# Transposing x for three of four token groups on VectorE, 32 x 32 blocks at a time, instead of on TensorE

## The diff under test

Group 0 stays as it was. For groups 1 to 3 TensorE makes no transposes of x. ScalarE normalizes x into `z_sb` (scale rstd, bias -mean x rstd, which VectorE computes as `nmr`), VectorE transposes `z_sb` into `xT_sb` with 16 operations a group, each on 32 source partitions and 32 target partitions with 16 blocks of 32 x 32, ScalarE rounds `xT_sb` into `xTh_sb` from SBUF, and VectorE subtracts from SBUF. The statistics of the next group now stand between the transposes and the subtraction, and the ctx_hi casts ahead of the transposes. `xT_sb` is laid out by sequence first. The weight chunks whose SBUF homes overlap `xT_sb` are loaded after the last subtraction.

```diff
--- before.py
+++ after.py
@@ -83,6 +83,8 @@
 FLAG_BANK = Z_BANKS[1]
 HD_BUFS = 3
 HALF = NT // 2
+SQ = 32
+TURNS = (P // SQ) ** 2
 
 
 def build(nc, x, ctxT, WhT, Wh, wg, wo, wffn, smalls, down_s, mask, out):
@@ -100,7 +102,7 @@
         wT_sb = at("wT_sb", 64 * KB, [H, B * S])
         ctx_sb = at("ctx_sb", 96 * KB, [H, NT])
         t_sb = at("t_sb", 112 * KB, [H, NT])
-        xT_sb = at("xT_sb", 120 * KB, [H, GB, S])
+        xT_sb = at("xT_sb", 120 * KB, [GB, H, S])
         xTh_sb = at("xTh_sb", 128 * KB, [H, GB, S], F32R)
         xTl_sb = at("xTl_sb", 136 * KB, [H, GB, S], F32R)
         wg_hi = at("wg_hi", 144 * KB, [H, H, P], F32R)
@@ -156,6 +158,7 @@
         ones = at("ones", top + 6.75 * KB, [P])
         carrier = at("carrier", top + 6.375 * KB, [1])
         rstd2 = at("rstd2", top + 6.3125 * KB, [B])
+        nmr = at("nmr", top + 5.6875 * KB, [GB])
 
         ps = ctx.enter_context(nc.psum_tensor("ps", [P, 8, 512], F32))
         w_copy = nc.dram_tensor("w_copy", (CH, P, WROW), F32).ap()
@@ -180,6 +183,7 @@
         std_ok, rstd_ok = sem("std_ok"), sem("rstd_ok")
         xn_ok, xt_mm = sem("xn_ok"), sem("xt_mm")
         xt_full, xt_hi, xt_lo = sem("xt_full"), sem("xt_hi"), sem("xt_lo")
+        nmr_ok, turn_ok = sem("nmr_ok"), sem("turn_ok")
         t_mm, t_ok = sem("t_mm"), sem("t_ok")
         v_mm, v_ok = sem("v_mm"), sem("v_ok")
         s_mm = sem("s_mm")
@@ -267,6 +271,7 @@
             sp.wait_ge(t_mm, H * GROUPS)
             sp.dma_start(wo_raw[:], wo).then_inc(wo_in, 16)
             sp.wait_ge(s_mm, GROUPS)
+            sp.wait_ge(xt_lo, B)
             load_w(W_OF_S)
             sp.wait_ge(w_mm, H * GROUPS)
             load_w(W_OF_W)
@@ -397,18 +402,17 @@
                     V_tile(g, 0)
                     V_tile(g, 1)
                     T_heads(g, first)
-                    xT_tile(g, 0)
-                    xT_tile(g, 1)
                     V_tile(g, 2)
                     V_tile(g, 3)
-                    xT_tile(g, 2)
-                    xT_tile(g, 3)
                 pe.wait_ge(t_ok, H * (g + 1))
+                if not first:
+                    pe.wait_ge(turn_ok, TURNS * g)
                 for b in range(GB):
-                    pe.wait_ge(xt_full, GB * g + b + 1)
+                    if first:
+                        pe.wait_ge(xt_full, b + 1)
                     for h in range(H):
                         mm = pe.matmul(bank(S_BANK)[:, h * P:(h + 1) * P],
-                                       t_sb[:, h, b * S:(b + 1) * S], xT_sb[:, h, b, :],
+                                       t_sb[:, h, b * S:(b + 1) * S], xT_sb[:, b, h, :],
                                        start=False, stop=True, skip_group_check=True)
                 mm.then_inc(s_mm, 1)
                 pe.wait_ge(xt_lo, GB * (g + 1))
@@ -692,13 +696,24 @@
                 src = bank(V_BANKS[b % 2]).rearrange("p (h e) -> p h e", h=H)
                 nc.scalar.activation(v_sb[:, bass.ds(g * H, H), b, :], src, ACT.Copy).then_inc(v_ok, 1)
 
-            def xT_out(g, b):
-                if b == 0:
-                    act.wait_ge(w_mm, H * g)
-                act.wait_ge(xt_mm, GB * g + b + 1)
+            def first_xT_out(b):
+                act.wait_ge(xt_mm, b + 1)
                 src = bank(TX_BANKS[b]).rearrange("p (k s) -> p k s", k=H)
-                nc.scalar.activation(xT_sb[:, :, b, :], src, ACT.Copy).then_inc(xt_full, 1)
+                nc.scalar.activation(xT_sb[:, b], src, ACT.Copy).then_inc(xt_full, 1)
                 nc.scalar.activation(xTh_sb[:, :, b, :], src, ACT.Copy).then_inc(xt_hi, 1)
+
+            def xT_high(g):
+                act.wait_ge(w_mm, H * g)
+                act.wait_ge(turn_ok, TURNS * g)
+                for b in range(GB):
+                    nc.scalar.activation(xTh_sb[:, :, b, :], xT_sb[:, b], ACT.Copy).then_inc(xt_hi, 1)
+
+            def x_norm(g):
+                act.wait_ge(nmr_ok, g)
+                for b in range(GB):
+                    nc.scalar.activation(z_sb[:, b, :], x_sb[:, bass.ds(g * GB + b, 1), :].rearrange("p o d -> p (o d)"),
+                                         ACT.Identity, scale=rstd[:, b:b + 1], bias=nmr[:, b:b + 1]
+                                         ).then_inc(xn_ok, 1)
 
             def A_group(g, first=False, last=False):
                 if first:
@@ -708,20 +723,20 @@
                     for b in range(1, GB):
                         V_out(g, b)
                     for b in range(GB):
-                        xT_out(g, b)
+                        first_xT_out(b)
+                    std_group(1, 0)
                 else:
                     V_out(g, 0)
                     V_out(g, 1)
                     act.wait_ge(s_mm, g)
                     T_out(g)
-                    xT_out(g, 0)
-                    xT_out(g, 1)
+                    xT_high(g)
+                    if not last:
+                        std_group(g + 1, 0)
                     V_out(g, 2)
                     V_out(g, 3)
-                    xT_out(g, 2)
-                    xT_out(g, 3)
                 if not last:
-                    std_group(g + 1, 0)
+                    x_norm(g + 1)
                 for e in range(H):
                     if last and e == 1:
                         act.wait_ge(a_ok, 1)
@@ -845,7 +860,7 @@
 
                 nc.vector.memset(carrier[:], 0.0)
 
-            def x_norm(g, first=False):
+            def x_stats(g, first=False):
                 if not first:
                     dve.wait_ge(x_in, 16 * g)
                     standing()
@@ -856,34 +871,65 @@
                 dve.drain()
                 for b in range(GB):
                     nc.vector.bn_aggr(mv[:, b, :], st6[:, b, :]).then_inc(mv_ok, 1)
+
+            def x_rstd(g):
                 dve.wait_ge(std_ok, g + 1)
                 nc.vector.reciprocal(rstd[:], std[:]).then_inc(rstd_ok, 1)
                 dve.wait_ge(rstd_ok, g + 1)
-                dve.wait_ge(xt_mm, GB * g)
+
+            def x_shift(g):
+                nc.vector.scalar_tensor_tensor(nmr[:], mv[:, :, 0], -1.0, rstd[:], ALU.mult, ALU.mult
+                                               ).then_inc(nmr_ok, 1)
+
+            def first_norm():
                 for b in range(GB):
-                    nc.vector.tensor_scalar(z_sb[:, b, :], x_sb[:, g * GB + b, :], mv[:, b, 0:1],
+                    nc.vector.tensor_scalar(z_sb[:, b, :], x_sb[:, b, :], mv[:, b, 0:1],
                                             rstd[:, b:b + 1], ALU.subtract, ALU.mult).then_inc(xn_ok, 1)
 
-            def xT_lo(g):
+            def x_turn(g):
+                dve.wait_ge(xn_ok, GB * (g + 1))
+                dve.wait_ge(s_mm, g)
+                for i in range(P // SQ):
+                    for j in range(P // SQ):
+                        rows, cols = slice(i * SQ, (i + 1) * SQ), slice(j * SQ, (j + 1) * SQ)
+                        nc.vector.transpose(xT_sb[cols, :, :, rows].rearrange("p b k s -> p (b k) s"),
+                                            z_sb[rows].rearrange("p b (k d) -> p (b k) d", k=H)[:, :, cols]
+                                            ).then_inc(turn_ok, 1)
+
+            def xT_lo(g, first=False):
                 for b in range(GB):
                     dve.wait_ge(xt_hi, GB * g + b + 1)
-                    nc.vector.tensor_tensor(
-                        xTl_sb[:, :, b, :], bank(TX_BANKS[b]).rearrange("p (k s) -> p k s", k=H),
-                        xTh_sb[:, :, b, :].bitcast(F32), ALU.subtract).then_inc(xt_lo, 1)
-
-            x_norm(0, first=True)
+                    src = bank(TX_BANKS[b]).rearrange("p (k s) -> p k s", k=H) if first else xT_sb[:, b]
+                    nc.vector.tensor_tensor(xTl_sb[:, :, b, :], src, xTh_sb[:, :, b, :].bitcast(F32),
+                                            ALU.subtract).then_inc(xt_lo, 1)
+
+            def ctx_high(g):
+                dve.wait_ge(t_mm, H * g)
+                dve.wait_ge(ctx_in, 16 * g)
+                for h in range(H):
+                    nc.vector.tensor_copy(ctx_hi[:, h], ctx_sb[:, h]).then_inc(ctx_hi_ok, 1)
+
+            x_stats(0, first=True)
+            x_rstd(0)
+            first_norm()
             dve.wait_ge(wg_in, 16)
             for e in range(H):
                 nc.vector.tensor_copy(wg_hi[:, e], wg_raw[:, e]).then_inc(wg_hi_ok, 1)
             dve.wait_ge(g_ok, H)
             nc.vector.tensor_copy(g_hi[:], g_sb[:]).then_inc(g_hi_ok, 1)
-            with dve.Fori(0, GROUPS - 1) as g:
+            xT_lo(0, first=True)
+            x_stats(1)
+            x_rstd(1)
+            x_shift(1)
+            ctx_high(1)
+            with dve.Fori(1, GROUPS - 1) as g:
+                x_turn(g)
+                x_stats(g + 1)
                 xT_lo(g)
-                x_norm(g + 1)
-                dve.wait_ge(t_mm, H * (g + 1))
-                dve.wait_ge(ctx_in, 16 * (g + 1))
-                for h in range(H):
```

(5 more changed lines are left out.)

## The program it belongs to

```python
def xattn(x, k, v, Wh, wg_w, wo_w, gn_gamma, gn_beta):   # x is layernorm(x)
    Q, K, V = (einsum('bshd,hde->bshe', t, Wh) for t in heads(x, k, v))
    scores = einsum('bshe,bthe->bhst', Q, K) / sqrt(hd)
    A = maximum(abs((scores * Dn).sum(axis=0)), 1.0)      # summed over the sequences
    O = einsum('hst,bthe->bshe', A, V).reshape(b, s, dim)
    Y = (O - mu) / sqrt(var + GN_EPS) * gn_gamma + gn_beta
    W = relu(x @ wg_w)
    return W * Y @ wo_w

def ffn(x, gate_w, up_w, down_w, gate_s, up_s, down_s):
    g = (x @ gate_w.T) * gate_s
    u = (x @ up_w.T) * up_s
    return (silu(g) * u) @ down_w.T * down_s

x = x + tanh(g_xattn[0]) * xattn(layernorm(x), ctx, ctx, ...)
x = x + tanh(g_ffn[0]) * ffn(layernorm(x), ...)
```

## The kernel as it stood

| what | value |
|---|---|
| time, median of 3 runs | 422.22 us |
| profiled execution: its time, its span | 420.89 us, 418.7 us |
| TensorE clock granted | 0.998 of full |
| busy over the span: PE, DVE, ACT, POOL | 97%, 48%, 39%, 16% |
| group 1 to 2 of stage A (22.03 to 44.57 us): PE, DVE, ACT, POOL busy | 22.54, 9.49, 11.12, 8.51 us |
| group 2 to 3 (44.57 to 67.12 us): the same | 22.55, 8.97, 11.19, 5.82 us |
| group 3 (67.12 to 89.70 us): the same | 22.58, 8.41, 11.19, 5.82 us |
| PE's share of the chain that ended last | 96% |

### Profiler output for the unedited kernel

One profiled execution on the slowest core, in us unless ns is written; L12 is line 12 of the kernel. 1 busy time (PEld: TensorE's weight loads), 2 busy tenths in 40 slices (PEclk: granted clock), 3 DMA queues, 4 the chain that ended last, 5 costly groups with the idle time before them and its releaser, 6 DMA issues.

```text
span 418.7 us, 5377 instructions
## 1 busy us (share of the span) xinstructions
PE 407.7 (97%) x2010; PEld 340.0 (81%) x2010; DVE 198.9 (48%) x372; ACT 165.2 (39%) x278; POOL 65.1 (16%) x57
## 2 busy tenths in 40 slices
PE   6999999999999979999999999999999999999995
PEld 4889889887888858888888888888888888888884
DVE  0861707046888979375235522236422236322234
ACT  3727264557869834324223222223222223322230
POOL 0372230409414000000000400000400001300002
PEclk9999999999999999999999999999999999999999
DMA  7893938164406000000000200000200000200002
GB/s 233 320 352 109 394 100 332 71 208 194 150 20 282 0 3 3 0 0 2 0 0 2 100 0 2 0 2 0 100 0 0 0 0 0 102 1 0 2 0 100
DMA packets 8260, 33.33 MB, mean 80 GB/s; under 512 B 1024, under 2 KB 1280, under 8 KB 7424
## 3 DMA queue, kind: packets, MB, share of 16 engines
q1 hardware_dynamic: 8240, 33.05, 21.6%
HBM read 28.85 MB, written 12.85 MB: 100 GB/s over the span
## 4 chain that ended last, share of the span: by engine, by line
PE 96%; DMA 1%; DVE 1%; issue 0%; SPq 0%; ACT 0%
PE ps L552 19%; PE ps L551 19%; PE ps L559 9%; PE ps L558 9%; PE ps L338 8%; PE ps L340 8%; PE ps L339 8%; PE ps L357 3%; PE ps L410 3%; PE ps L467 2%; PE ps L495 2%; PE ps L366 2%; DMA ctx_sb<-in_ctxT 1%; PE ps L378 1%; PE ps L444 1%; DVE x_sb L1099 0%
## 5 line engine op out<-in xcount | busy, mean ns | idle before, releaser
L551 PE MATMUL ps<-x2h_sb,w_sb 128*128 128x512 f32 (+1 forms) x360 | 137.8, 384 | 0.0
L552 PE MATMUL ps<-x2l_sb,w_sb 128*128 128x512 f32 (+1 forms) x360 | 137.7, 384 | 0.0
L1061 DVE SCALAR_TENSOR_TENSOR ps<-ps,small,silu_sb 128x512 f32<-128x512 f32 x43 | 32.6, 759 | 114.6 <-PE ps L552 112.3
L551 PEld LDWEIGHTS ps<-x2h_sb,w_sb 128*128 128x128 f32 x360 | 67.6, 188 | 13.9 <-DVE x2l_sb L964 0.5
L552 PEld LDWEIGHTS ps<-x2l_sb,w_sb 128*128 128x128 f32 x360 | 67.6, 188 | 13.4
L558 PE MATMUL ps<-w_sb,hd_sb 128*128 128x512 f32 x176 | 69.1, 392 | 0.0
L559 PE MATMUL ps<-w_sb,hd_sb 128*128 128x512 f32 x176 | 68.6, 390 | 0.0
L806 ACT ACTIVATE silu_sb<-ps,small 128x512 f32<-128x512 f32 x43 | 29.7, 690 | 83.4 <-PE ps L552 83.4
L813 ACT ACTIVATE hd_sb<-ps 128x512 fp32r<-128x512 f32 x43 | 25.8, 600 | 85.7 <-DVE ps L1061 85.7
L330 POOL TENSOR_TENSOR x_sb<-sum_sb,x_sb 128x512 f32<-128x512 f32 x14 | 17.6, 1291 | 264.9 <-DVE sum_sb L1090 264.9
L1064 DVE TENSOR_TENSOR hd_sb<-ps,hd_sb 128x512 fp32r<-128x512 f32 x43 | 29.8, 692 | 30.1 <-ACT hd_sb L813 30.1
(11 more groups left out here) (108 smaller groups left out, 512.0 us busy)
## 6 DMA issues: line engine op xcount, KB each, us to landing
w_copy<-in_wffn SPq DMA_DIRECT2D x11, 768.0 KB, 9.9
w_sb<-w_copy SPq DMA_DIRECT2D x11, 768.0 KB, 6.0
out_x<-x_sb SPq DMA_DIRECT2D x15, 256.0 KB, 2.0
x_sb<-in_x SPq DMA_DIRECT2D x3, 1024.0 KB, 13.5
ctx_sb<-in_ctxT SPq DMA_DIRECT2D x3, 1024.0 KB, 4.9
ctx_sb<-in_ctxT SPq DMA_DIRECT2D x2, 512.0 KB, 6.6
x_sb<-in_x SPq DMA_DIRECT2D x2, 512.0 KB, 8.5
wg_raw<-in_wg SPq DMA_DIRECT2D x1, 1024.0 KB, 10.3
```

Of the source, the lines that this page charges most:

```text
L551: pe.matmul(dst, w_sb[c][:, cols], x_hi, start=start, stop=False)
L552: return pe.matmul(dst, w_sb[c][:, cols], x_lo, start=False, stop=stop)
L1061: nc.vector.scalar_tensor_tensor(u, u, small[:, US0 + c:US0 + c + 1], silu_sb[:, c % 2, :], ALU.mult, ALU.mult).then_inc(hd_ok, 1)
```

## On the chip

The kernel now needs 0.61% less time.

The kernel takes 420.24 us (median of 8 runs, 418.30 to 420.64), against 421.97 us for the kernel before in the same series (8 runs, 421.25 to 423.43). The ratio is 0.9939, 95% interval 0.9921 to 0.9958: faster by 0.6%, some 2.6 us (1.8 to 3.3) where 4.9 had been forecast. The two medians themselves differ by 1.7 us. The profiled execution took 418.67 us with a span of 416.5 us.

What follows compares the result with a forecast made beforehand. TensorE was taken to bound the kernel where the change acts, its chain gapless from transposes to score matmuls. 422.2 - 5.2 saved + 0.3 for group 1 = 417.3 us, the likeliest; range 416.0 to 421.5.

Steps and rivals of the forecast that it cites:

- VectorE's row of work in group 1: Group 1, VectorE: transposes end at 37.4, subtractions at 43.1 against 42.8 us wanted; costs 0.3 us at 0.6 an operation.
- The saving on TensorE: Groups 1 to 3, TensorE: two runs of eight transposes leave each group, 0.87 us a run, 5.2 us in all.
- the price of a transpose: VectorE, 16 a group: bound of 0.48 to 0.69 us each, 7.7 to 11.0 us a group; 0.6 used for group 1.
- their start: Group 1, VectorE: transposes start where the ctx_hi casts or ScalarE's normalization end, at about 27.8 us.
- The statistics: Group 1, VectorE, between transposes and subtractions: four statistics with their averages take 2.9 us.
- the subtractions from SBUF: Group 1, VectorE, end of its work: four subtractions at 0.69 us each, ending at 43.1 us.
- Slack in groups 2 and 3: Transposes start about 3 us after the preceding scores, with some 3 us of slack unless group 3's x load is late.
- Its load: VectorE, per group: busy 15 to 18 us of a period shrinking to 20.8, from about 9 of 22.5; it fits.
- The order of VectorE's work: VectorE: the load fits the period, but the order of its work is tight in group 1.
- The other side: VectorE transposes stall per block, about 1.07 us each; three groups at about 25 us, kernel about 430. Slower by over 0.3%: 0.18.
- the upper part of the range: Whole kernel: the upper part of 416.0 to 421.5 us was meant for slower transposes.

## Review

### Why the prediction was right, and where it missed

The kernel became faster because TensorE no longer makes the transposes of x in three groups, which held it for 5.2 us. Most of this was lost again, 3.4 us, because VectorE's row of work in group 1, from its casts to its last subtraction, ended too late for TensorE: the 16 new transposes took 11.71 us where 9.6 were forecast, and they started 1.2 us late.

- **The saving on TensorE, 5.2 us: right.** It was said that two runs of eight transposes, 0.87 us each, leave the chain in each of three groups. With only half of VectorE's new transposes made (the rest of the transposed x left as group 0 had left it, so that its results are wrong), the three groups took 62.40 us against 67.65 before, 5.25 less, and the kernel took 415.54 us.
- **The main cause of the smaller result: VectorE's row of work in group 1 was mis-sized.** The forecast let the row end 0.3 us late. It ended so late that TensorE stood 1.35 us ahead of the scores and 1.54 us ahead of W; group 1 took 24.22 us where 20.85 is possible. The two waits are 2.89 us of the difference; the other 0.5 shows as busy time of TensorE, 21.33 us against 20.84, whose matmul ends are modelled. With half of the transposes all of that is gone. With the same blocks in twice as many operations (0.97 us more VectorE work a group) groups 1 and 2 got 0.97 and 0.98 us longer. So VectorE's time sets when group 1 ends, and in group 2 it just meets TensorE's.
- **First mis-sized term: the price of a transpose.** It was put at 0.6 us, out of a span of 0.48 to 0.69 taken from other operations of the same width. It is 0.732 us in a row of 16, outside that span; the 16 take 11.71 us, 2.1 more than the 9.6 forecast. (The 0.48 was four normalizations divided by four, 1.91 / 4; their starts are 0.46 us apart, so this bound was even further off.) The forecast had also said that a price above 0.6 lands on the end, which is what happened.
- **Second: their start.** From the first W of group 0 to the first transpose 5.8 us were forecast (27.8 - 22.03), and 7.0 us it was. The forecast took the casts of ctx at 1.43 us, and they took 3.64, because GpSimd's subtractions now got between them. ScalarE's normalization, 2.94 us long, ended only at 28.1 us, 6.5 us after the first W, and would have made the start late by itself: with GpSimd held back until the four casts were done, these took 1.43 us again, VectorE waited 1.65 us for ScalarE instead, and only 0.46 us came back in group 1. The statistics were right and the subtractions from SBUF were 0.4 us quicker than forecast, so the row ended 24.2 us after the first W of group 0 instead of 21.1 (1.2 + 2.1 + 0.1 between operations - 0.4 = 3.0 us later, 3.1 before rounding).
- **Slack in groups 2 and 3: half right.** They took 20.91 and 20.81 us, the forecast 20.8. But the 3 us of slack claimed for them was not there in group 2: VectorE's round was 20.92 us, just TensorE's, and the lengthened transposes showed in it in full. Its load had been put at 15 to 18 us a group; in group 2 it was 20.25.
- **The order of VectorE's work was not the fault.** With the statistics moved behind the subtraction the three groups took 66.90 us instead of 65.94, since they had filled the time in which VectorE waits for ScalarE.
- **The other side** was a stall at each block, 1.07 us an operation and about 430 us. The price is indeed paid with the elements or blocks and hardly by the operation, but an operation takes 0.70 us against the 0.54 of a normalization, 1.3 times as long and not twice.

By these terms: 5.2 saved, less 3.4 in group 1, less 0.1 in group 2, is 1.7 us, which is what the three groups show (67.65 - 65.94). The repeated runs, with the scatter of the rest of the kernel in them, say 0.6%, or 1.8 to 3.3 us; their medians differ by 1.7. The time of 420.24 us lies in the range of 416.0 to 421.5, but 2.9 us above the likeliest. It is there because the upper part of the range was left for slower transposes: by the forecast's own prices, even the highest, 0.69 us, gave no more than 418.7 us (422.2 - 5.2 + 1.7).

The Trainium skill, in "SBUF — State Buffer", section "Who interferes with whom", says that casts and other fast one-input passes of VectorE can take a port pair that GpSimd shares, that whoever issues first keeps it for the whole instruction while the other is blocked, and that the order of issue decides who loses. The trace agrees on the lock: a cast took 1.52 us beside a subtraction of GpSimd (1.41 us) after the change, and before it the subtraction took 2.08 us and the cast 0.42. The recorded starts do not show the order at work: in both kernels GpSimd's instruction begins 0.17 us ahead of this cast, and yet it loses before the change and wins after it.

### What to carry to other kernels

Work taken from the busiest engine is worth its full time only while the engine that receives it stays below the new, shorter round: here VectorE went from 9 to 20 us of a round of 20.8, and the saving was cut at the one group whose row of work began late. Price a new operation by a run of itself, not by another of the same width: it comes 16 times in a row here, and 0.13 us each made 2.1. When work moves between engines, look again at what contends: the casts lost 2.2 us to GpSimd, more than the 1.9 that VectorE was spared by giving the normalization away. With the normalization left on VectorE the three groups took 65.37 us, 0.57 less than with it on ScalarE. The kernel took 418.0 us then, but of the 2.2 us between the medians only the 0.57 can be traced.

### What the runs showed of the hardware

- A transpose of 32 x 32 blocks in fp32 on VectorE took 0.732 us in a row of 16 (11.71 us) for 32 partitions x 512 elements and 0.396 us in a row of 32 (12.68 us) for 256: about 0.67 us per 512 elements and 0.06 us an operation. Whether the elements or the blocks are paid for, these runs don't tell, as both fell together. The normalizations of 128 x 512 followed each other at 0.46 us. The Trainium skill, in "Vector Engine (DVE) Microarchitecture Reference", section 3.8 ("The reshape front-end and per-opcode configuration"), says of this mode: "Pipelined to sustain one element per cycle per lane." No run here shows the length of a cycle, so this is not tested; the trace has fp32 transposes at 1.31 ns an element, slower than the subtraction with two SBUF inputs, whose 512 elements came every 0.592 us, 1.16 ns an element with what an operation pays of its own in it (four in 2.46 us, the last of them 0.684).
- Which of the two, VectorE's casts or GpSimd's subtractions, waits for the other can flip with what surrounds them, at the same 0.5 us between the first cast and GpSimd's start: 1.43 us or 3.63 us for the same four casts. Four normalizations ahead of them kept the casts short in five of six places seen, and in the sixth the first cast started 0.06 us after the last normalization had ended instead of overlapping it. What decides it stays open; it wasn't tried by itself.
